# Self attention one unit earlier, the second norm's tail spread over later units and the next pair

### Which function is being tuned?

```python
x = _layernorm(x + _L0_attn_ref(x, ...))          # 32 query heads, 8 key heads of 16, rope, causal softmax, Wo
x = _layernorm(x + _L0_xattn_ref(x, context, ...))
x = _layernorm(x + _L0_ffn_ref(x, ...))           # sigmoid gate, 4 of 16 experts per token, shared expert

def _L0_xattn_ref(x, context, Wq, Wkv, Wout, b_out, g):
    q = softmax(Wq x over each head's 64 channels) * scale
    k = softmax(Wk context over the 512 columns); v = Wv context
    out = Wout (ctx(k, v) applied to q) + b_out
    return (out - mean) * rsqrt(var + 1e-05) * g

scores = sigmoid(x @ gate_w.T) + bias             # the gate: decides the experts of a token
```

### Which lines change?

The numbers of the units change, not the arithmetic. On all engines self attention's steps are issued one unit earlier: its first product in unit 0, the turn in unit 1, scores in 2 and 3, turned probabilities in 4 and 5, weighted values in 6, the output projection in 7, and the first norm's statistics in unit 7 in place of the next unit 0. On TensorE the key contraction goes from the end of unit 0 to the front of unit 1. ScalarE's root of the second norm goes from unit 5 to unit 6, VectorE's norm to the end of unit 6, TensorE's turn to unit 7; the split of the turned x2, the gate and the score go to unit 0 of the next pair and GpSimd's copy of x2 to its unit 4. One more iteration follows the last for these. The output projection uses another PSUM bank (1024 to 1536). The diff (indentation cut by eight columns):

```diff
 def walk(eng, attention, iteration):
     attention(0)
-    iteration(0, True, True, False)
-    iteration(1, True, True, True)
+    iteration(0, True, True, False, False)
+    iteration(1, True, True, True, False)
     with eng.Fori(2, PAIRS - 1) as j:
-        iteration(j, True, True, True)
-    iteration(PAIRS - 1, False, True, True)
-    iteration(PAIRS, False, False, True)
+        iteration(j, True, True, True, True)
+    iteration(PAIRS - 1, False, True, True, True)
+    iteration(PAIRS, False, False, True, True)
+    iteration(PAIRS + 1, False, False, False, True)
 def q_tile(j, u, lag):
...
             pe.wait_ge(s_xl, j + 1)
             if due(j):
                 pe.wait_ge(s_ot, j)
-            if due(4 * j - 3):
-                pe.wait_ge(s_ln1, 4 * j - 3)
             parts = [(xt_h, wqkv_h), (xt_h, wqkv_l), (xt_l, wqkv_h)]
             for lo, n in ((0, 512), (512, 256)):
                 for i, (x, w) in enumerate(parts):
...
         def turn_qk(j):
             pe.wait_ge(s_rope, 4 * j + 4)
+            if due(4 * j - 3):
+                pe.wait_ge(s_ln1, 4 * j - 3)
             for r in range(REP):
                 pe.transpose(pa[:, 1024 + 128 * r:1152 + 128 * r],
                              qk_cos[:, :, :, :].rearrange("p a b c -> p (a b c)")[:, 128 * r:128 * r + 128], ident[:])
...
         def out_proj(j):
             pe.wait_ge(s_ot, j + 1)
             for r in range(REP):
-                mm = pe.matmul(pa[:, 512:1024], o_t[:, r].rearrange("p b q -> p (b q)"), wo[:, r, :],
+                mm = pe.matmul(pa[:, 1024:1536], o_t[:, r].rearrange("p b q -> p (b q)"), wo[:, r, :],
                                start=(r == 0), stop=(r == REP - 1))
             mm.then_inc(s_wo, 1)
...
                                    start=(i == 0 and c == 0), stop=(i == 3 and c == HC - 1))
             mm.then_inc(s_gate, 1)
-        def iteration(j, attend, keys, prev):
+        def iteration(j, attend, keys, prev, older):
             for u in range(8):
                 qj, qu = q_tile(j, u, 0)
                 tj, tu = q_tile(j, u, 2)
+                if prev and u == 1:
+                    k_contract(j - 1)
                 if q_runs(j, u, 2, keys, prev):
                     q_turn(tj, tu)
                 if keys:
...
                     k_turn(*k_tile(j, u))
                 if q_runs(j, u, 0, keys, prev):
                     q_product(qj, qu)
+                if older and u == 0:
+                    gate(j - 2)
                 if prev and u == 5:
                     variance(j - 1)
                 if prev:
-                    if u == 0:
-                        k_contract(j - 1)
                     if u == 2:
                         k_matrix(j - 1)
                     if u == 4:
                         final(j - 1)
                 if attend:
+                    if u == 0:
+                        qkv(j + 1)
                     if u == 1:
-                        qkv(j + 1)
+                        turn_qk(j + 1)
                     if u == 2:
-                        turn_qk(j + 1)
+                        scores(j + 1, 0)
                     if u == 3:
-                        scores(j + 1, 0)
+                        scores(j + 1, 1)
                     if u == 4:
-                        scores(j + 1, 1)
-                    if u == 5:
                         turn_prob(j + 1, 0)
                         turn_prob(j + 1, 1)
-                    if u == 6:
+                    if u == 5:
                         turn_prob(j + 1, 2)
                         turn_prob(j + 1, 3)
+                    if u == 6:
+                        weigh_values(j + 1)
                     if u == 7:
-                        weigh_values(j + 1)
+                        out_proj(j + 1)
                 if prev:
-                    if u == 6:
+                    if u == 7:
                         turn_x2(j - 1)
-                    if u == 7:
-                        gate(j - 1)
-                if attend and u == 7:
-                    out_proj(j + 1)
         walk(pe, attention, iteration)
...
             split_x1(j, 1)
             act.wait_ge(s_setv, SETV)
-        def iteration(j, attend, keys, prev):
+        def iteration(j, attend, keys, prev, older):
             for u in range(8):
                 qj, qu = q_tile(j, u, 0)
                 tj, tu = q_tile(j, u, 2)
                 if attend and u == 0:
                     split_x(j + 1)
+                if older and u == 0:
+                    x2t_hi(j - 2)
                 if attend and u == 7:
                     o_out(j + 1)
+                if attend and u == 2:
+                    q_out(j + 1)
                 if q_runs(j, u, 2, keys, prev):
                     q_tout(tj, tu)
                 if k_runs(u, keys, prev):
...
                         kx_out(j - 1)
                     if u == 5:
                         root_o(j - 1)
+                    if u == 6:
+                        root2(j - 1)
+                if attend and u == 1:
+                    values(j + 1)
                 if keys:
                     k_exp(j, u)
                 if q_runs(j, u, 0, keys, prev):
                     q_exp(qj, qu)
+                if older and u == 0:
+                    score_out(j - 2)
                 if keys and prev:
                     if u == 0:
                         split_c(j, 1)
...
                 if prev:
                     if u == 4:
                         centre(j - 1)
-                    if u == 5:
-                        root2(j - 1)
-                    if u == 6:
-                        x2t_hi(j - 1)
-                    if u == 7:
-                        score_out(j - 1)
                 if attend:
-                    if u == 1:
-                        values(j + 1)
-                    if u == 2:
-                        q_out(j + 1)
-                    if u in (3, 4):
-                        a_exp(j + 1, u - 3)
-                    if u == 5:
+                    if u in (2, 3):
+                        a_exp(j + 1, u - 2)
+                    if u == 4:
                         prob_out(j + 1, 0)
                         prob_out(j + 1, 1)
+                    if u == 5:
+                        prob_out(j + 1, 2)
+                        prob_out(j + 1, 3)
                     if u == 6:
                         split_c(j + 1, 0)
-                        prob_out(j + 1, 2)
-                        prob_out(j + 1, 3)
         act.preload_act_table_set("natural_log_exp_and_others")
         act.wait_ge(s_wqkv, 16)
...
         def norm1_stats(j):
             dve.wait_ge(s_wo, j + 1)
             dve.wait_ge(s_ld_x, 16 * (j + 1))
-            dve.tensor_tensor(y1[:], pa[:, 512:1024], x_st[:], ALU.add).then_inc(s_ln1, 1)
+            dve.tensor_tensor(y1[:], pa[:, 1024:1536], x_st[:], ALU.add).then_inc(s_ln1, 1)
             dve.wait_ge(s_ln1, 4 * j + 1)
             dve.bn_stats(st1[:], y1[:]).then_inc(s_ln1, 1)
             dve.wait_ge(s_ln1, 4 * j + 2)
...
             norm1_stats(j)
             norm1(j)
-        def iteration(j, attend, keys, prev):
+        def iteration(j, attend, keys, prev, older):
             for u in range(8):
                 qj, qu = q_tile(j, u, 0)
                 tj, tu = q_tile(j, u, 1)
+                if u == 1 and prev and keys:
+                    norm1(j)
+                if q_runs(j, u, 1, keys, prev):
+                    q_total(tj, tu)
                 if u == 0 and prev:
                     k_sums(j - 1)
-                if u == 0 and prev and keys:
-                    norm1_stats(j)
-                if u == 1 and prev and keys:
-                    norm1(j)
-                if prev:
-                    if u == 6:
-                        norm2(j - 1)
-                    if u == 7:
-                        x2t_lo(j - 1)
-                if q_runs(j, u, 1, keys, prev):
-                    q_total(tj, tu)
                 if keys:
                     k_max(j, u)
                 if q_runs(j, u, 0, keys, prev):
                     q_max(qj, qu)
                 if prev and u == 2:
                     m_out(j - 1)
+                if prev and u == 6:
+                    norm2(j - 1)
+                if older and u == 0:
+                    x2t_lo(j - 2)
                 if attend:
+                    if u == 0:
+                        rotate(j + 1)
                     if u == 1:
-                        rotate(j + 1)
+                        key_blocks(j + 1)
                     if u == 2:
-                        key_blocks(j + 1)
+                        a_softmax(j + 1, 0)
                     if u == 3:
-                        a_softmax(j + 1, 0)
-                    if u == 4:
                         a_total(j + 1, 0)
                         a_softmax(j + 1, 1)
-                    if u == 5:
+                    if u == 4:
                         a_total(j + 1, 1)
+                    if u == 7:
```

(11 more changed lines are left out.)

### What does the profiler show before the change?

The page is one execution under the profiler, slowest core; times in us unless marked ns, Lnnn a source line. Parts: engine busy times, 40 slices in busy tenths (PEclk is TensorE's granted clock), DMA queues, the critical chain, the costliest instruction groups (busy, mean ns, idle before and its releaser), DMA issues. The chain is left out here.

```text
span 766.3 us, 12935 instructions
## 1 busy us (share of the span) xinstructions
PE 591.6 (77%) x3976; PEld 376.4 (49%) x3984; DVE 538.8 (70%) x881; ACT 438.5 (57%) x838; POOL 248.7 (32%) x268
## 2 busy tenths in 40 slices
PE   3458788887986978879867672848999999999730
PEld 1234454454544544545443331327888888887300
DVE  4626789588697796886977544856877877875476
ACT  3134665666667566666666534036777777786132
POOL 1041433333333343333333120024333233230673
PEclk9878999899999999999999986768999999999955
DMA  8001010010200200931003000345899999994575
GB/s 268 0 1 55 1 56 0 15 56 1 68 0 0 68 0 14 286 97 55 0 0 111 0 15 19 109 143 201 308 325 328 333 319 336 325 315 143 161 218 194
DMA packets 31836, 94.73 MB, mean 124 GB/s; under 512 B 4992, under 2 KB 5632, under 8 KB 28096
## 3 DMA queue, kind: packets, MB, share of 16 engines
q1 hardware_dynamic: 25920, 75.77, 29.3%
q0 software_dynamic: 5888, 18.62, 7.7%
HBM read 73.66 MB, written 20.71 MB: 123 GB/s over the span
## 5 line engine op out<-in xcount | busy, mean ns | idle before, releaser
L991 POOL TENSOR_TENSOR q_e<-q_e,qrec 128x512 f32<-128x512 f32 x64 | 66.8, 1043 | 144.5 <-DVE qrec L851 142.5
L1597 DVE SCALAR_TENSOR_TENSOR w_l<-gu_raw,w_h 128x1024 f16<-128x1024 f32 x52 | 61.4, 1222 | 44.9 <-ACT w_h L1380 44.0
L1683 POOL DMA_INDIRECT xg<-x_rows,at_x x52 | 51.2, 985 | 43.0 <-POOL at_x L1680 43.0
L464 PE MATMUL px<-ident,q_e 128*128 128x128 f32 x256 | 44.0, 298 | 23.1 <-POOL q_e L991 21.8
L625 ACT ACTIVATE k_e<-pk,kmx 128x512 f32<-128x512 f32 x64 | 44.0, 688 | 23.1 <-DVE kmx L832 22.4
L653 ACT ACTIVATE x_q<-px 128x512 f32<-128x512 f32 x64 | 37.9, 592 | 31.1 <-PE px L464 15.7
L464 PEld LDWEIGHTS px<-ident,q_e 128*128 128x128 f32 x256 | 31.1, 150 | 49.8 <-POOL q_e L991 32.9
L645 ACT ACTIVATE q_e<-q_e 128x512 f32<-128x512 f32 x64 | 40.4, 632 | 24.7 <-DVE q_e L841 24.7
L1380 ACT ACTIVATE w_h<-gu_raw 128x1024 f16<-128x1024 f32 x52 | 51.8, 1045 | 0.0
L985 POOL TENSOR_TENSOR prob<-prob,arec 128x1024 f32<-128x1024 f32 x16 | 32.5, 2036 | 58.8 <-DVE arec L810 58.8
L846 DVE TENSOR_REDUCE qsum<-q_e 128x8 f32<-128x512 f32 x64 | 43.3, 676 | 8.7 <-ACT q_e L645 8.6
(11 more groups left out here) (233 smaller groups left out, 1570.9 us busy)
## 6 DMA issues: line engine op xcount, KB each, us to landing
gu_raw<-wgu_dram SPq DMA_DIRECT2D x26, 1024.0 KB, 6.3
dn_raw<-wdn_dram SPq DMA_DIRECT2D x26, 512.0 KB, 7.7
y_rows<-ysb SPq DMA_DIRECT2D x52, 192.0 KB, 6.9
y_rows<-zero SPq DMA_DIRECT2D x1, 6144.0 KB, 28.5
xt_st<-xt_dram SPq DMA_DIRECT2D x8, 256.0 KB, 2.8
ctx_st<-ctx_dram SPq DMA_DIRECT2D x8, 256.0 KB, 3.9
x_st<-x_dram SPq DMA_DIRECT2D x8, 256.0 KB, 2.9
ctxt_st<-ctxt_dram SPq DMA_DIRECT2D x8, 256.0 KB, 2.7
```

What stands on the lines that cost most here:

```text
L464: mm = pe.transpose(px[:, 512 + 128 * t:640 + 128 * t], q_e[:, u % 2, 128 * t:128 * t + 128], ident[:])
L991: pool.tensor_tensor(q, q, qrec[:, u, :].unsqueeze(2).to_broadcast([128, XH, XD]), ALU.mult).then_inc(s_qnorm, 1)
L1597: dve.scalar_tensor_tensor(w_l[:, s, lo:hi], gu_raw[:, s, lo:hi], WS, w_h[:, s, lo:hi], ALU.mult, ALU.subtract).then_inc(s_gul, 1)
L1683: pool.indirect_dma_start(xg[0:LANES, q], None, x2_rows, bass.IndirectOffsetOnAxis(ap=at_x[0:LANES, q:q + 1], axis=0)).then_inc(s_ldx[q], 16)
```

### What were the times without the change?

| what | us |
|---|---|
| median of 3 runs | 767.71 |
| the profiled execution's own time | 768.16 |
| its span in the trace | 766.3 |
| from 200 to 250 us: TensorE busy, of 50 | 41.56 |
| the same, VectorE | 40.01 |
| the same, ScalarE | 31.78 |
| the same, GpSimd | 18.60 |
| granted TensorE clock there, share of full speed | 0.97 |
| key contraction (L436), one pair | 3.65 |
| output projection of self attention (L380), one pair | 3.70 |
| gate products (L494), first start to last end, 245.38 to 246.14 | 0.76 |
| low half of turned x2 (L891) | 0.69 |
| addition of x1 in the second norm (L875) in this pair | 2.16 |

### What was predicted before the run?

The order of the lists, a chain TensorE to VectorE to ScalarE and back, bounds the kernel. Added 3.8 and about 2 us against 2.0, 1 and about 2.6 made 0.2 a pair, 1.4 over seven: 769 us, 758 to 781.

### Did it help?

The kernel now needs 3.5% more time.

The changed kernel takes 795.33 us (median of 4 runs, 792.51 to 797.88) against 768.76 us before: a ratio of 1.0351, 95% interval 1.0317 to 1.0384. It is slower by 26.6 us.

What follows compares the result with a forecast made beforehand.

Steps and rivals of the forecast that it cites:

- Waits, not work, set the pace: Pair loop: no engine is full (VectorE 40.0, TensorE 41.6 of 50 us); the chain between engines bounds it, work unchanged.
- The waits for both roots go: ScalarE's 3.6 us wait at the second norm's root, mostly covered in unit 6, and VectorE's 2.02 us for the first go.
- the slowed addition shrinks by about 1 us: VectorE's addition of 2.16 us, slowed while GpSimd works, may shrink by about 1 us.
- TensorE stalls some 3 us ahead of the gate: Unit 0: VectorE's low half ends 5.4 us after the residual addition begins, TensorE is through at about 2.5.
- Behind it 4.1 us of product, so the rotation of queries and keys waits 4.9 us: After the stall, 0.8 us of gate and 4.1 of product; VectorE's rotation waits about 4.9 us instead of 1.12.
- The other waits, about 2 us more: VectorE waits about 2 us more where scores and the second root's inputs now come closer.
- 0.2 us a pair, over seven pairs: Net sum of waits on VectorE: 0.2 us a pair, 1.4 over seven pairs, within an error of 1.5 a pair.
- The strongest way to the other side: Late units give the whole 3.6 us and the rotation's wait is half covered: a pair loses 1.5 us, time 757 us.

### Why was the prediction wrong?

The main cause of the 26.6 us is the gate's new place. It stands on TensorE ahead of self attention's first product, and it needs VectorE's low half of the turned x2 (what is left of it beside its f16 rounding), which comes only after the query maximum of unit 0. TensorE stands idle for 3.6 to 4.4 us in every pair of the loop, and the product behind the stall runs for the most part at about half the clock. With the gate put behind that product, and nothing else altered, the kernel took 765.43 us instead of 795.33 (768.60 before, measured beside it). With the stall filled by matmuls whose result nobody reads it took 783.72 us, so about 12 us of the loss were the clock; the other 15 us are there at full clock too. By stretches, the five loop pairs became 22.9 us longer and what follows the loop 5.7, while the pairs ahead of it gained 3.3. A pair is counted here from one residual addition of the first norm on VectorE to the next; where one pair is told, it is the one from 199.20 to 256.02 us, at the same place as that from 198.77 to 249.99 before.

- **Waits, not work, set the pace.** Right for VectorE, which was busy for 39.7 us of the pair where it had been 41.2, while a loop pair went from 51.22 to a median of 55.57 us. It failed for TensorE: with the same 248 matmuls its busy time rose from 42.8 to 45.1 us, as the product took longer.
- **The waits for both roots go, 2.02 us for the first norm's and 3.6 us for the second's, and the slowed addition shrinks by about 1 us.** Right, with more to gain than was forecast: neither wait is left in the loop, the addition takes 0.69 instead of 2.16 us, and from the start of the second norm to the next residual addition the pair became 4.9 us shorter (15.73 to 10.87), where about 3.6 had been counted. About 0.9 of that is only moved: the low half and a reciprocal now stand ahead of the second norm.
- **TensorE stalls some 3 us ahead of the gate.** The right mechanism, a little short: 3.6 to 4.4. The low half ended 6.3 us after the residual addition began, not 5.4, and TensorE was through at 2.0 us, not 2.5.
- **Behind it 4.1 us of product, so the rotation of queries and keys waits 4.9 us.** This is the step that failed first of all. The 4.1 us were read where the engine had been busy right before, at a granted clock of 1.00; behind an idle stretch of 4 us the clock was granted at 0.53 to 0.58, and the product took 5.5 to 6.9 us. The rotation waited 7.45 us on average (29.8 over four pairs), 8.33 in the pair told here. With the clock kept full by the filled stall the product took 4.07 us and the rotation waited 5.51 us. The Trainium skill says of this in "TensorE: Matmul & The Clock Gate", Part 1 (the HAM clock gate), that "the default state is throttled, and activity releases the throttle". The trace agrees: 0.53 after 4.00 us without a matmul, and 1.00 in the same place once the stall was filled.
- **The other waits, about 2 us more.** Too small as well: in the pair told here the waits for the key product, the turned keys, the query product, the scores and the second root's input came to 4.2 us, where only 0.57 had stood there; at full clock they still came to 4.2 us. From the residual addition to the start of the second norm the pair became 10.5 us longer (35.49 to 45.95), where about 3.8 had been counted, and 7.6 us longer at full clock. So the clock alone does not explain the miss: with the stall filled the kernel's 783.72 us would still have lain above the forecast's upper end of 781.
- **0.2 us a pair, over seven pairs.** It was 4.35 us in the loop pairs, and the pairs are not alike: the first pair with a second norm has no older gate in its unit 0 and gained 4.8 us (47.49 against 52.25). That is more than the new order is worth, as this pair holds no low half, gate or score at all; with the gate behind the product a loop pair took 50.24 us, a gain of 1.0. What follows the loop, up to the last low half, was put at nothing and became 5.7 us longer. That stays with the gate behind the product (6.0) and nearly goes with the second norm's tail back in its own pair (0.6); which wait makes it was not followed.
- **The strongest way to the other side, a gain through the late units.** The late units did give their time back, 4.9 us in the pair told here, but the rotation's wait was not covered. With self attention moved alone the kernel took 765.88 us, a ratio of 0.9967 (0.9947 to 0.9986); with the second norm's tail moved alone it took 808.11 us. The two halves do not add up (-2.7 and +39.5 us against +26.6 together), which was not followed further.

### What carries over to other kernels?

When a piece that waits for another engine is moved to a new place in an engine's list, put it behind the work that needs nothing from it, not ahead of it: here swapping two neighbours in TensorE's list was worth 30 us of 795. And take the duration of work that will follow a new stall of TensorE from a row that also follows a stall; the row read at full clock was too small here by a factor of up to 1.7 (4.06 us against 6.93). A first or last pair that lacks one piece of the loop is a free control, which points at the piece; how much can be won it overstates, as the piece's own work is missing too (47.49 us against 50.24 with the gate in a better place).

### What did the runs show of the hardware?

- Filling TensorE's idle time with 18 matmuls that nobody reads made the kernel faster by 11.6 us (783.72 against 795.33).
- One f32 addition on VectorE with both operands and the result in SBUF took 2.16 us while GpSimd was normalising the softmax of self attention, and 0.69 us when GpSimd stood still. In the kernel before GpSimd's operation runs from 234.42 to 236.68, and the addition from 235.07 to 237.23, so it ends 0.55 us after GpSimd does, nearly the 0.69 us that it takes by itself (times on GpSimd are rough). The lines are of GpSimd and VectorE before, and of VectorE after:

```profile
234.42 2.26 POOL L985 TENSOR_TENSOR prob<-prob,arec 128x1024 f32<-128x1024 f32 x1 [2.37 <-DVE arec L810]
```

```profile
235.07 2.16 DVE L875 TENSOR_TENSOR y<-y,xres 128x512 f32<-128x512 f32 x1
```

```profile
246.05 0.69 DVE L877 TENSOR_TENSOR y<-y,xres 128x512 f32<-128x512 f32 x1
```

The Trainium skill says in "SBUF — State Buffer", Terms, that VectorE and GpSimd arbitrate for a shared pair of SBUF ports, which one of them holds for its full instruction while the other fully blocks. These rows agree with that, with 1.5 us lost by the addition.
